# A decoder layer on eight cores: warm-up operands, expert biases and last norms in other places, and new orders

**Profiler page.** How to read it: one execution, slowest core, us unless ns; L and a number is a source line. 1 busy time by engine, 2 the same in 40 slices (tenths; PEclk the granted TensorE clock), 3 DMA queues, 4 the chain that set the end, 5 groups by cost and what they waited for, 6 DMA issues and landing times.

```text
span 63.4 us, 1563 instructions; the slowest of 8 cores (62.5 to 63.5 us)
## 1 busy us (share of the span) xinstructions
PE 55.7 (88%) x594; PEld 37.1 (59%) x594; DVE 35.0 (55%) x120; ACT 33.9 (54%) x73; POOL 9.0 (14%) x26
## 2 busy tenths in 40 slices
PE   3999999999999999999679999989999799999100
PEld 1234787766756766775347467757478288887000
DVE  4570946963379822867911499648737555403500
ACT  0752975331980988206078602993697747720740
POOL 5849100000000006000060000003002000000600
PEclk9999999999999999999999999999999999999985
DMA  0988988999710000000000000000000000000022
GB/s 0 184 98 298 342 227 261 277 339 324 275 36 10 0 0 0 0 0 10 0 0 5 0 0 10 0 0 0 0 0 0 0 0 0 0 0 0 0 83 83
DMA packets 2334, 4.54 MB, mean 72 GB/s; under 512 B 396, under 2 KB 1176, under 8 KB 2328
## 3 DMA queue, kind: packets, MB, share of 16 engines
q1 hardware_dynamic: 2304, 4.44, 24.6%
q10 hardware_dynamic: 24, 0.02, 0.1%
HBM read 4.19 MB, written 0.26 MB: 70 GB/s over the span
## 4 chain that ended last, share of the span: by engine, by line
PE 73%; ACT 12%; DVE 7%; issue 2%; POOL 1%; DVEq 1%; ACTq 0%
PE S L667 9%; PE G L659 8%; PE G L833 7%; PE G L946 4%; DVE nm L499 4%; PE G L870 4%; PE G L852 3%; PE G L684 3%; PE S L805 3%; ACT e L315 3%; PE S L755 3%; PE G L693 3%; PE G L705 3%; PE S L912 3%; PE G L876 3%
## 5 line engine op out<-in xcount | busy, mean ns | idle before, releaser
L499 DVE TENSOR_REDUCE nm<-S 128x8 bf16<-128x1024 f32 x8 | 9.5, 1221 | 2.8 <-PE S L755 2.8
L667 PE MATMUL S<-ones_bf 128*128 128x512 bf16 x17 | 6.5, 541 | 1.1 <-DVE ones_bf L584 1.1
L315 ACT ACTIVATE e<-S 128x1024 f32<-128x1024 f32 x4 | 3.9, 1021 | 2.2 <-PE S L816 2.2
L194 POOL TENSOR_TENSOR rs_r<-mv_r,neg_half 128x1 f32<-128x1 f32 x2 | 1.1, 548 | 24.3 <-DVE mv_a L518 24.3
L667 PEld LDWEIGHTS S<-ones_bf 128*128 128x128 bf16 x17 | 2.0, 126 | 4.1 <-issue 2.5
L315 ACT ACTIVATE e<-S,key_bias 128x1024 f32<-128x1024 f32 x4 | 4.3, 1111 | 0.0
L946 PE MATMUL G<-wup,h_t 128*128 128x256 f32 x16 | 3.8, 379 | 0.0
L504 DVE STREAM_TRANSPOSE ut<-G 128x512 f32<-128x512 f32 x4 | 2.8, 700 | 1.1 <-PE G L833 1.1
L484 DVE SCALAR_TENSOR_TENSOR q_a<-G,first_in,parity 128x256 f32<-128x256 f32 x4 | 1.9, 480 | 2.6 <-PE G L684 2.6
L194 POOL TENSOR_TENSOR rs_b<-mv_b,neg_half 128x1 f32<-128x1 f32 x2 | 1.1, 547 | 15.2 <-DVE mv_b L464 15.2
L522 DVE TENSOR_TENSOR q_b<-G,parity 128x256 f32<-128x256 f32 x4 | 1.6, 412 | 2.8 <-PE G L870 2.8
(11 more groups left out here) (167 smaller groups left out, 126.0 us busy)
## 6 DMA issues: line engine op xcount, KB each, us to landing
wb<-in_wb SPq DMA_DIRECT2D x2, 512.0 KB, 8.0
wup<-in_wup SPq DMA_DIRECT2D x1, 640.0 KB, 11.9
wdn<-in_wdn SPq DMA_DIRECT2D x1, 584.0 KB, 10.8
wq<-in_wq SPq DMA_DIRECT2D x2, 128.0 KB, 3.7
wk<-in_wk SPq DMA_DIRECT2D x1, 256.0 KB, 4.3
wv<-in_wv SPq DMA_DIRECT2D x1, 256.0 KB, 4.4
c_t<-in_ctx SPq DMA_DIRECT2D x1, 256.0 KB, 5.3
wo_a<-in_wo_a SPq DMA_DIRECT2D x1, 256.0 KB, 7.1
```

The lines of the kernel that those rows point to most:

```text
L194: gp.tensor_tensor(rs[b][:, :], mv[b][:, 1:2], neg_half[:, :], ALU.pow).then_inc(rs_ok[b], 1)
L315: ac.activation(e[b][:, 2 * j:2 * j + 2, :, :, :].rearrange("p r c a q -> p (r c a q)"), S[:, 2 * j:2 * j + 2, :, :, :].rearrange("p r c a ...
L499: v.tensor_reduce(nm[b][:, 2 * j:2 * j + 2, 0:HP], S[:, 2 * j:2 * j + 2, :, :, :].rearrange("p r c a k -> p r (c a) k"), op=ALU.max, axis= ...
L667: mm(dst.rearrange("p (n k) -> p n k", k=P), ones_bf[:, :], ones_bf[:, :].unsqueeze(1).to_broadcast([P, 4, P]), start=True, stop=True)
```

**Timings so far.**

- time before, median of 3: 65.47 us (65.30 to 65.82)
- profiled execution: its own time: 65.51 us
- its span, slowest core (all cores 62.5 to 63.5 us): 63.5 us
- granted TensorE clock, mean of each core: 0.983 to 1.0 of full speed
- busy: TensorE: 55.7 us, 88%
- busy: VectorE: 35.0 us, 55%
- busy: ScalarE: 33.9 us, 54%
- busy: GpSimd: 9.0 us, 14%
- chain of waits, shares: TensorE 73%, ScalarE 12%, VectorE 7%

**Task.**

```python
# 1: causal self-attention, 16 heads of 16, its input normed with g and b
x = LN(x + (softmax(causal(q @ k.T / 4)) @ v) @ Wo + bo)        # q, k, v = LN(x)*g+b times Wq, Wk, Wv, plus bq, bk, bv
# 2: attention over ctx (mask), input RMS-normed, output gated
x = LN(x + sigmoid(rms(x) @ wg.T) * (softmax(masked(q @ k.T / 4)) @ v) @ wo.T)
# 3: 8 experts of inner size 64, the best 2 of each token, and a shared expert
probs = softmax(x @ gate_w.T); combine = top-2 of probs, made to sum to 1
down  = einsum("td,ebd->teb", x, wd) + bd                        # 512 inner columns
y     = einsum("teb,edb->td", gelu(down) * combine, wu) + combine @ bu
y     = y + gelu(x @ ws_d.T + bs_d) @ ws_u.T + bs_u
out   = LN(x + y)
```

**Change tried.**

- GROUPS goes from 4 to 2: the two bias rows of `bd` are gone from the rows that are split into three bf16 parts, and `group_row` is half as wide. `bd` comes in as a load of its own, last in the queue, spread over 128 partitions (256 KB).
- ScalarE copies each half of `bd` into its PSUM bank (`inner_bias`) before `down` accumulates on it. The four bias matmuls are gone.
- `keep_clock` reads the constant 1.0 that the program itself lays in memory at its start, not `ones_bf`, and waits for nothing. The calls are 10, 6 and 4 long where they were 11, 5 and 1; the 4 stand at another place.
- The last norm is one VectorE instruction that subtracts the mean, multiplies and writes the output tile. `nmu` and the two ScalarE steps are gone.
- ScalarE, VectorE and TensorE run their work in new orders; GpSimd swaps two small pieces at the start.

```diff
-GROUPS = 4
+GROUPS = 2
...
-                sp.wait_ge(out_ok[b], 2)
+                sp.wait_ge(out_ok[b], 1)
                 sp.dma_start(out[b], o_out[b][:, :]).then_inc(out_st, 16)
             sp.wait_ge(out_st, 16 * NB)
 
@@ -218,10 +220,10 @@
                              base=OFF, pattern=[[-1, EXT]], channel_multiplier=1).then_inc(pattern_ok, 1)
             pool.wait_ge(fill_ok, 1)
             rstd(0, mv_x, rs_x, OF_X)
+            ones_beside(1)
+            rstd(1, mv_x, rs_x, OF_X)
             ones_beside(0)
-            ones_beside(1)
             select_earlier()
-            rstd(1, mv_x, rs_x, OF_X)
             norm_a(0)
             norm_a(1)
...
                 ac.activation(share[b][:, :], lg[b][:, 0:NE], ACT.Tanh, bias=mid[b][:, :]).then_inc(tanh_ok[b], 1)
+
+            def inner_bias(b, half):
+                if half == 0:
+                    act.wait_ge(z_ok[b], 1)
+                else:
+                    act.wait_ge(e_ok[1][b], 2)
+                act.wait_ge(bd_ld, 16)
+                dst = (GA[b], bank(2 * b))[half][:, 0:INNER // 2]
+                ac.activation(dst, bd[:, half * INNER // 2:(half + 1) * INNER // 2], ACT.Copy).then_inc(seed_ok[b][half], 1)
...
-            def centre_c(b):
-                act.wait_ge(mv_ok[b], MEAN_C)
-                ac.activation(ycc[b][:, :], GA[b][:, 0:D], ACT.Identity, bias=nmu[b][:, :]).then_inc(out_ok[b], 1)
-
-            def norm_c(b):
-                act.wait_ge(rs_ok[b], OF_C)
-                act.wait_ge(out_ok[b], 1)
-                scaled(o_out[b], ycc[b][:, :], rs_c[b][:, :]).then_inc(out_ok[b], 1)
-
             ac.activation(warm[:, :], neg_half[:, :], ACT.Exp)
+            spread_groups()
...
             centre_x(1)
             norm_x(1)
-            spread_groups()
             keys_a(0)
             normed_a(1)
+            keys_a(1)
+            values_a(0)
             spread_heads()
-            keys_a(1)
             turned_maxima(0, 0)
-            values_a(0)
+            weights(0, 0, 0)
             weights(0, 0, 1)
-            weights(0, 0, 0)
             scale_weights()
+            values_b(0)
             keys_b(0)
-            values_b(0)
             values_a(1)
             turned_maxima(0, 1)
             residual_a(0)
@@ -411,48 +413,48 @@
             centre_a(0)
             rms_a(0)
             turned_xr(0)
+            norm_a(0)
+            keys_b(1)
             values_b(1)
-            keys_b(1)
             residual_a(1)
+            turned_maxima(1, 0)
             centre_a(1)
             rms_a(1)
-            turned_maxima(1, 0)
             turned_xr(1)
             weights(1, 0, 0)
+            gate_b(0)
             weights(1, 0, 1)
             turned_maxima_half(1, 1, 0)
             turned_maxima_half(1, 1, 1)
-            gate_b(0)
             weights(1, 1, 0)
-            norm_a(0)
+            inner_bias(0, 1)
             weights(1, 1, 1)
+            norm_a(1)
+            gate_b(1)
+            inner_bias(0, 0)
             centre_b(0)
-            gate_b(1)
             norm_b(0)
+            ac.activation(warm[:, :], neg_half[:, :], ACT.Gelu)
+            inner_bias(1, 0)
             turned_x2(0)
-            norm_a(1)
-            ac.activation(warm[:, :], neg_half[:, :], ACT.Gelu)
-            inner(0, 1)
             centre_b(1)
+            inner_shared(0)
             norm_b(1)
             router_tanh(0)
-            inner_shared(0)
             turned_x2(1)
             inner(0, 0)
+            inner_bias(1, 1)
             residual_c(0)
+            inner_shared(1)
             inner_turned(0, 0)
             router_tanh(1)
-            inner_shared(1)
             inner(1, 0)
             residual_c(1)
+            inner(0, 1)
             inner(1, 1)
             inner_turned(1, 0)
+            inner_turned(1, 1)
             inner_turned(0, 1)
-            inner_turned(1, 1)
-            centre_c(0)
-            norm_c(0)
-            centre_c(1)
-            norm_c(1)
 
         @block.vector
...
                 v.tensor_tensor(y_b[b][:, :], z_b[b][:, :], x1[b][:, :], ALU.subtract)
+
+            def statistics_b(b):
                 dve.drain()
                 statistics(b, y_b[b][:, :], st_b, mv_b)
...
+            def norm_c(b):
+                dve.wait_ge(rs_ok[b], OF_C)
+                v.tensor_scalar(o_out[b][:, :], GA[b][:, 0:D], mv_c[b][:, 0:1], rs_c[b][:, :], ALU.subtract,
+                                ALU.mult).then_inc(out_ok[b], 1)
 
             def masks():
...
             dve.drain()
             v.tensor_tensor(below[:, :], part_of[:, 1:2], part_of[:, 2:3], ALU.add)
             statistics_x(0)
-            statistics_x(1)
+            split_rows()
             negate_g()
             normed_a(0)
-            split_rows()
+            statistics_x(1)
             queries_a(0, 0)
             queries_a(0, 1)
             normed_a(1)
             maxima(0, 0, 1)
             maxima(0, 0, 0)
-            masks()
             queries_a(1, 0)
             queries_a(1, 1)
+            masks()
+            maxima(0, 1, 0)
             maxima(0, 1, 1)
-            maxima(0, 1, 0)
             attended(0, 0)
...
-            weighted(0, 1)
             weighted(0, 0)
             logits(1)
             choice(1)
             router_weights(1)
             weighted(1, 0)
             weighted(1, 1)
+            weighted(0, 1)
             statistics_c(0)
-            mean_c(0)
             statistics_c(1)
-            mean_c(1)
+            norm_c(0)
+            norm_c(1)
 
         @block.tensor
         def _(pe):
...
@@ -664,8 +671,8 @@
 
             def keep_clock(dst, n):
                 for _ in range(n):
-                    mm(dst.rearrange("p (n k) -> p n k", k=P), ones_bf[:, :],
-                       ones_bf[:, :].unsqueeze(1).to_broadcast([P, 4, P]), start=True, stop=True)
+                    mm(dst.rearrange("p (n k) -> p n k", k=P), nc.const_aps.tensor(1.0, (P, P), BF16),
+                       nc.const_aps.tensor(1.0, (P, 4, P), BF16), start=True, stop=True)
 
             def turn_x(b):
                 pe.wait_ge(xn_ok[b], 2)
...
                         pe.wait_ge(wdn_ld, 16)
-                    if half == 0:
-                        pe.wait_ge(z_ok[b], 1)
-                    else:
-                        pe.wait_ge(e_ok[1][b], 2)
-                    bias_row(dst, 2 + half, slice(0, D))
+                    pe.wait_ge(seed_ok[b][half], 1)
                 last = mm(dst, t3[b][:, k, :], wdn[:, k, half * INNER // 2:(half + 1) * INNER // 2], start=False,
                           stop=(k == KC - 1), skip_group_check=True)
                 if k == KC - 1:
...
             value_a(1, 0)
             turn_maxima(0, 0, 0)
             scores(0, 0)
+            query_a(1, 1)
+            subtract(0, 0)
             value_a(1, 1)
-            subtract(0, 0)
+            key_b(0, 1)
             key_b(0, 0)
...
+            turn_maxima(0, 1, 1)
             scores(0, 1)
             subtract(0, 1)
             out_a(0)
             attend(0, 1, 0)
+            mask_half(1, 0, 0)
+            attend(0, 1, 1)
             key_b(1, 0)
-            attend(0, 1, 1)
-            mask_half(1, 0, 0)
-            mask_half(1, 0, 1)
             turn_xr(0)
             key_b(1, 1)
             query_b(0, 0)
             query_b(0, 1)
             value_b(1)
+            maxima_half(1, 0, 0)
+            mask_half(1, 0, 1)
             maxima_half(1, 0, 1)
-            maxima_half(1, 0, 0)
             gate_b(0, 0)
             out_a(1)
-            turn_maxima(1, 0, 0)
+            gate_b(0, 1)
+            turn_maxima(1, 0, 1)
             scores(1, 0)
+            subtract(1, 0)
             turn_xr(1)
-            subtract(1, 0)
             query_b(1, 0)
             query_b(1, 1)
             mask_half(1, 1, 0)
-            gate_b(0, 1)
+            attend(1, 0, 0)
             maxima_half(1, 1, 0)
+            gate_b(1, 0)
             mask_half(1, 1, 1)
-            attend(1, 0, 0)
             maxima_half(1, 1, 1)
             attend(1, 0, 1)
             turn_maxima_half(1, 1, 0)
@@ -1016,20 +1019,18 @@
             out_b(0)
             attend(1, 1, 0)
             attend(1, 1, 1)
-            gate_b(1, 0)
             gate_b(1, 1)
-            keep_clock(bank(3), 5)
+            keep_clock(bank(3), 6)
             turn_x2(0)
             out_b(1)
+            keep_clock(bank(3), 4)
+            router(0)
+            down(0, 0, 0)
             down(0, 1, 0)
-            router(0)
+            down(0, 0, 1)
+            turn_x2(1)
             down(0, 1, 1)
-            down(0, 0, 0)
-            down(0, 0, 1)
-            keep_clock(bank(3), 1)
-            turn_x2(1)
             turn_tail(0)
-            turn_inner(0, 1)
             router(1)
             down(1, 0, 0)
             turn_inner(0, 0)
@@ -1040,8 +1041,9 @@
             turn_tail(1)
             turn_inner(1, 0)
             up(0, 0)
+            turn_inner(1, 1)
```

(63 more changed lines are left out.)

**Effect.** The kernel now needs 1.1% less time.

| | before | changed |
|---|---|---|
| median of 20 executions each | 65.39 us (65.20 to 65.94) | 64.78 us (64.32 to 68.19) |
| ratio | | 0.9894, 95% interval 0.9873 to 0.9914 |
| profiled execution: its span | 63.5 us | 62.9 us |
| spans of the eight cores | 62.5 to 63.5 us | 62.1 to 62.9 us |

The ratio is 0.69 us of 65.39 (0.56 to 0.83), where 1.4 us were forecast.

What follows compares the result with a forecast made beforehand. The prediction took TensorE's own order, 73% of the chain of waits, as the bound. Its gains of 0.7, 0.3, 0.2 and 0.4 us sum to 1.6 off 65.47, so 63.9, called 64.0 us after a small loss; range 62.9 to 65.3 us.

Steps and rivals of the forecast that it cites:

- Ten products end 0.7 us sooner ... I count 0.7 us, as what follows is packed TensorE work: Kernel start: ten warm-up products of ones, not waiting for VectorE's fill, end sooner, still behind the first transpose's input; 0.7 us.
- The tanh of the gate stands on the chain for 0.38 us; it moves to an earlier place; I count 0.3 us: Second stage: the gate's tanh, ahead of an exponential on the chain, moves earlier; bias copy replacing x1 scaling about even; 0.3 us.
- The four bias matmuls cost about 0.11 us each; with what the copies give back I count 0.2 us: Experts' stage: dropping four bias matmuls saves 0.4 us of chain; ScalarE copies and waits give part back; 0.2 us net.
- One VectorE step takes 0.42 us, which ends near 60.65: 0.4 us less: Last norm: one VectorE step over 256 PSUM columns follows the last power, ready at 60.21 us; old end 61.04; 0.4 us.
- The way to the other side: Experts' stage: sequence 1's bias copy delays sequence 0's turned x2; start about 2 us later, 66.2 us; slower by over 1%: 0.07.

**Why the prediction was wrong.**

The forecast was 64.0 us, 1.4 us less than before; measured were 64.78 us, 0.69 us less. The direction was right and the size was twice too large. The main cause: ending the warm-up products some 0.7 us sooner, forecast as the largest gain, bought nothing that could be measured (ratio 0.9995 with only this changed), and what the change did win comes from many small pieces, the largest of them the shorter last norm (0.25 us).

**"Ten products end 0.7 us sooner ... I count 0.7 us, as what follows is packed TensorE work": this step failed.** The products do end that much sooner (median over the cores 5.20 us with only the start changed, 5.93 before). But with only this changed in the kernel before, the time was 0.9995 of it (0.9957 to 1.0033), and with only this put back in the changed kernel it was 64.74 us where the changed kernel takes 64.78. Behind the first transpose come projections whose weights are still on their way: in the first of these two, TensorE waited 0.2 to 0.9 us for `wk` on five of the six cores whose input was in time. On the slowest core of the changed kernel `wq`'s second half came 5.96 us after its issue, at 8.54 us. With three projections freed from their weights the key projection of sequence 1 started at 9.44 to 9.95 us where it started at 9.50 to 10.40, and the kernel took 64.50 us: the median of 9.50 us is 0.74 us ahead of the kernel before, so the 0.7 us would be there if the weights were. Before, the products of ones hid this: from the first query to that point it took 3.38 to 3.40 us on the five cores where the ones ended last (5.93 or 5.94 us), and 3.54 to 3.77 us on the three where they ended sooner. With only the start changed it took 3.87 to 4.59 us on those five of six cores, so what was won ahead of the first query was lost behind it. The metric is the slowest of eight cores, so a gain in the median core (0.27 us in the profiles of the whole change) that the latest core doesn't share is mostly lost; with only the start changed even the middle one of the eight cores gained nothing clear (a span of 63.21 us on average against 63.26). I had checked the input of the transpose against the ones on one core, and not the weights of the next three projections. On three of the eight cores of the kernel before the eleven products took 4.04 to 4.47 us instead of the 4.88 I had read, so less than 0.7 us stood there; and the ten products do not end "still behind that input" everywhere: on six cores of the changed kernel the input is the later one (they end at 4.39 to 4.99 us, it is ready at 4.80 to 5.08).

**"The tanh of the gate stands on the chain for 0.38 us; it moves to an earlier place; I count 0.3 us": wrong, in sign too.** The move alone in the kernel before made the stretch from `xr` to `x2` of sequence 1 0.17 us longer (17.00 us instead of 16.83). It goes between two exponentials; the second one is pushed back, and TensorE's next mask, which overwrites what that exponential reads, waits 0.27 us for it. In the whole change the stretch is 0.13 us longer (16.96 instead of 16.83). Of these, 0.07 us come back when `x2` of sequence 0 is centred ahead of the other sequence's gate and bias copy.

**"The four bias matmuls cost about 0.11 us each; with what the copies give back I count 0.2 us": too large in the stretches.** Only three of the four stand on the chain of waits of the kernel before; beside the one the prediction shows, these two:

```profile
51.79 0.12 PE G L663
...
52.99 0.11 PE S L663
```

With the matmuls put back, the experts' stretch (from `x2` of sequence 1 on) was 0.11 us longer and the stretch before it 0.07 us shorter: 0.04 us net. That run's time was 0.2 us above the changed kernel's by the ratios (0.9925 against 0.9894), but it also makes a copy at the start 0.21 us longer, and the intervals overlap. The changed kernel's experts' stretch is 0.19 us shorter than before; by subtraction the other 0.08 us are the new orders.

**"One VectorE step takes 0.42 us, which ends near 60.65: 0.4 us less": right mechanism, wrong size.** The stretch is 0.25 us shorter on every core, in the whole change and alone. The step took 0.54 to 0.55 us: the 0.42 us was the duration of another VectorE instruction over 256 columns of PSUM, and the instruction that takes the mean and the power from two columns is longer.

**The way to the other side** (the turned `x2` of sequence 0 waits for a bias copy that waits for `z_b` of sequence 1, and costs 2 us) happened, and cost about 0.13 us. On the slowest cores that tile was done at 48.17 us where it was done at 46.14, and the router started at 48.23 where it started at 47.25. Most of this is hidden, as the prediction argued, because TensorE needs `x2` of sequence 1 next. But not all: the transpose of `x2` of sequence 1 now starts 0.69 us behind the start of its scaling, with TensorE busy until then, where it starts 0.56 us behind it in the kernel before and with the bias matmuls put back. The chain of waits of the changed kernel runs over this bias copy. (2 us later with 1.4 us won would be 66.1 us, not the 66.2 of the prediction.)

**Not foreseen:** between the key projection and `xr` of sequence 1 the changed kernel is 0.15 us shorter. The traces point to the masked maxima of sequence 0, whose first half now goes ahead of the second mask: counted from `xr` of sequence 0, VectorE starts on them at 3.90 us where it was 4.04. No run had this alone.

**Not foreseen either:** in the old order VectorE makes the mask row ahead of the queries of sequence 1, and the mask lands late on some cores. In the profiles of four kernels with the old order (32 cores), VectorE waited 0.9 to 1.6 us for the mask on four cores (it got it at 13.4 to 14.1 us), and the stretch from the key projection to `xr` of sequence 1 took 22.23 to 22.94 us there, where it is 22.18 or 22.19 on the others. In the profiles of seven kernels with the new order (56 cores) it is 22.03 to 22.06 everywhere. In one of the four kernels, the one with only the norm changed, such a core was the slowest of the eight. That this is a part of the gain in the time is likely, and not shown: no run had the mask's place alone.

**What stays open:** the fixed stretches make 0.46 us. The other 0.2 us (0.10 to 0.37 by the interval) would be the start and the mask. The two tests of the start show nothing, though each could hide about 0.3 us; how the rest is divided lies within what these runs can't resolve.

**What to carry to other kernels.**

When work ahead of the first input is cut, look past that input: write down for each of the next few products when its weights land, on every core, and take the latest. The time is that of the slowest core, so a gain is real only where the latest core has it too; stretches of the timeline that are equal on nearly all cores to 0.02 us tell changes of 0.1 us that the times can't. Look at the cores that are not equal, too: here they were those that waited for a late mask. An instruction on the chain may be moved only after asking what its new neighbours feed: ahead of an exponential it holds back whoever waits for that exponential's bank.

**What the runs showed of the hardware that was not expected.**

The same load lands at very different times: `wk` (256 KB) took 3.6 to 5.1 us from issue to landing over the eight cores of the changed kernel, the second half of `wq` (128 KB) up to 6.0 us.

GpSimd's power of a single column took 0.83 us instead of 0.55 where VectorE was working on two SBUF tensors (changed kernel, core 5):

```profile
3.69 0.56 DVE L493 SCALAR_TENSOR_TENSOR rowu<-rowt,below 128x328 f32<-128x328 bf16 x1
...
3.83 0.83 POOL L196 TENSOR_TENSOR rs_x<-mv_x,neg_half 128x1 f32<-128x1 f32 x1 [0.77 <-DVE mv_x L466]
```

On core 2, where the rows landed late and VectorE began this at 4.56 us, the same power took 0.55 us. The Trainium skill, "SBUF — State Buffer", section "Who interferes with whom", says that a VectorE instruction with two SBUF inputs contends with a GpSimd instruction that reads SBUF; this case agrees, with 0.28 us. It does so only where VectorE was first: on the four cores of the changed kernel where VectorE began this at 3.56 to 3.69 us the power took 0.69 to 0.83 us, and on core 0, where VectorE began 0.22 us into the power, it took 0.55 us. VectorE's new order at the start brings this overlap to the first power; before, it could meet the second one (0.94 us on core 0).

In the profiled execution of the kernel with the first gate product of sequence 1 late again, the granted clock of one core fell to its lower level of 1.2 GHz in the middle of dense work. Of two cores in the same stretches (us, busy times of TensorE, its weight loads, VectorE, ScalarE and GpSimd, then the granted clock, 1.00 being 2.4 GHz; core 0 first, then core 3):

```profile
40.00:42.00 2.00, 1.87 (x14) 1.16 (x10) 0.44 (x1) 1.97 (x4) 0.00 (x0) 0.69 0.02 4
42.00:44.00 2.00, 2.00 (x33) 1.36 (x32) 1.35 (x4) 0.38 (x1) 0.00 (x0) 0.50 0.00 0
```

```profile
40.00:42.00 2.00, 1.87 (x34) 1.38 (x36) 0.69 (x3) 1.97 (x4) 0.00 (x0) 1.00 0.00 0
42.00:44.00 2.00, 2.00 (x20) 1.22 (x13) 1.72 (x5) 0.60 (x3) 0.55 (x1) 1.00 0.00 0
```

TensorE's busy time was the same on both before and during the fall. The core lost 1.5 us by it (B to C 18.58 us instead of 17.03).
